# Weights' maxima over partitions by a transpose and a diagonal product, in the setup of an attention kernel

## Chip, cores and metric

One core of one Trainium2 chip runs the whole kernel. The metric is the time of one execution in microseconds (us), the median of several runs. The profile is one further execution, with the span of the core and every instruction's start.

## What is computed

```
xn = layernorm(x, g_in)                      # x: 2 x 2048 x 512
q  = (xn @ Wq) * 64**-0.5                    # 16 heads of 64
k, v = split(xn @ Wkv)                       # one shared head of 64
k, v = [null_k; k], [null_v; v]              # from cond, one null key
sim = q k^T + [null_bias; bias]              # bias: 16 x 2048 x 2048
sim = where(causal or mask, -max, sim)
out = layernorm(softmax(sim) v @ Wo, g_out)
result = x + out
```

All arrays are float32. The kernel holds each operand as two float16 halves (high and low) and sums three products of halves. So that the halves stay in range, each weight matrix is scaled by a factor made from its largest absolute value, which has to be known on all partitions before the first half is made.

## The kernel before

The 2048 rows are handled in 16 tiles t of 128, each with 16 heads and 2 batch rows. The loop over t (scores, bias, exponential, transposes, product with the values) begins at about 70 us. Ahead of it stands a setup, which this text is about. Every engine runs its own list of instructions in the order of the program; semaphores are all that orders one engine against another.

- **SP** loads x, then the query weights in four pieces (L463), the key and value weights and the output weights. It loads x's second tile when TensorE has transposed the first, and the bias when `weights_ready` and `product_ready` say that the query weights were read for the last time.
- **VectorE** (block.vector, L1305 on) clears small tiles, fills row 64 of `qb` with a constant, for both halves of the buffer (L1307), makes the mask row (L1150), and takes x's mean and variance (`moments_x`). `weight_maxes` takes each partition's largest absolute value: four maxima over `wq32` (L1073), then `wkv32` multiplied by the input gain in four pieces (L1079) and its maxima (L1062), and the product L1084, which hands over with `maxes_ready`. Then it normalises x (`norm_x`, L1188). `scales` waits for `allmax_ready`, makes the scales (L1067 on), hands the square to GpSimd with `square_ready` (L1097), scales `nv` twice (L1102, L1103), waits for `root_ready` and makes `gq` (L1105 to L1107), which releases ScalarE with `scales_ready`. After that come the low halves of x and of the weights (L1054).
- **GpSimd** (block.gpsimd, L546 on) makes the identity, turns x's variance into 1/std (`x_std`, L555 and L556), multiplies three pieces of `wq32` with the null key (`null_product`, L664), reduces the maxima over the partitions (`over_partitions`, L658), takes the square root (L673), makes the fourth product, and reduces the null columns' maxima (`over_partitions(2, 14, 16)`), ahead of `x_std(1)`. A third reduction, for the output weights, comes later.
- **TensorE** transposes normalised x (L746) and waits for the weights; then come eight query units, the keys and the values of tile 0 (L727). **ScalarE** takes the transposes as high halves (L908), then waits for `scales_ready` and makes the weights' high halves (L984).
- `values_low` on VectorE, ahead of the values, uses the second reduction (L1067 at 61 us).

```
def over_partitions(n, a, e):
    eng.wait_ge(maxes_ready, n)
    nc.gpsimd.partition_all_reduce(allmax[:, a:e], maxes[:, a:e], P, ABSMAX).then_inc(allmax_ready, 1)
```

## Time and profile before

| | us |
|---|---|
| median of 3 runs (lowest, highest) | 1933.34 (1931.27, 1933.92) |
| profiled execution | 1927.51 |
| its span on the core | 1925.5 |
| TensorE busy, share of the span | 1727.5, 90% |
| VectorE | 1641.6, 85% |
| ScalarE | 1396.7, 73% |
| GpSimd | 881.1, 46% |

A row of a timeline gives start, duration, engine, line, operation, the tile written and those read, the shape (partitions x elements) and how many instructions it merges; in brackets, how long the engine was idle before it and what ended the wait ("issue": nothing that the profile shows). DVE is VectorE, ACT ScalarE, POOL GpSimd, PE TensorE, PEld its weight loads. Spans of GpSimd's instructions are rough. The tables of busy time by stretch tell where the engines work at once and where one waits for the next.

### The profile page before, as it was taken

What the parts mean: (1) busy time and instruction counts of PE and PEld (TensorE: products, weight loads), DVE (VectorE), ACT (ScalarE), POOL (GpSimd) and SP (SyncE); (2) the same over time, 40 slices, a digit from 0 to 9 for tenths busy, and PEclk for the clock granted to TensorE, in tenths of its full rate; (3) what the DMA queues carried; (4) which work ended last, traced back from release to release, by engine and by line L of the source; (5) the groups of instructions that cost most, each with busy time, mean ns of one, the idle gap of its engine ahead of it and who ended that gap; (6) DMA issues with size and microseconds to landing.
All of it is one profiled execution on the core that took longest, in us unless ns stands there. A gap on an engine that the chain in (4) does not pass through costs nothing.

```text
span 1925.5 us, 60082 instructions
## 1 busy us (share of the span) xinstructions
PE 1727.5 (90%) x22928; PEld 1367.8 (71%) x22928; DVE 1641.6 (85%) x4346; ACT 1396.7 (73%) x2893; POOL 881.1 (46%) x1261
## 2 busy tenths in 40 slices
PE   1689998898989998998998999999999998999997
PEld 1477776777778776776766767777777776776775
DVE  7787887888888978888888888898899888989986
ACT  2486776677777767777777777777778777778784
POOL 2164343232323216676565655564464444446444
PEclk9799999999999999999999999999999999999999
DMA  3132333232322318878768778776768566666662
GB/s 127 34 89 79 89 90 96 70 100 75 107 80 92 109 59 163 168 166 183 167 150 184 162 168 163 159 175 153 154 155 169 146 154 153 141 159 158 166 158 65
DMA packets 324830, 251.96 MB, mean 131 GB/s; under 512 B 276225, under 2 KB 282881, under 8 KB 321538
## 3 DMA queue, kind: packets, MB, share of 16 engines
q1 hardware_dynamic: 322464, 239.39, 51.8%
q10 hardware_dynamic: 2082, 8.73, 2.2%
q8 instruction: 184, 3.01, 0.6%
q14 instruction: 100, 0.82, 0.1%
HBM read 164.18 MB, written 8.39 MB: 90 GB/s over the span
## 4 chain that ended last, share of the span: by engine, by line
PE 60%; DVE 18%; issue 10%; ACT 9%; DMA 1%; POOL 1%; DVEq 0%; POOLq 0%; ACTq 0%
PE tp L727 16%; PE tp L820 12%; DVE ps L1294 8%; PE sp L808 7%; PE sp L810 6%; PE op L844 5%; PE op L848 4%; PE op L846 4%; ACT ps L958 4%; DVE ptl L1054 3%; DVE qa L1054 2%; PE tp L808 2%; ACT pth L908 2%; PE tp L810 2%; ACT qa L908 2%
## 5 line engine op out<-in xcount | busy, mean ns | idle before, releaser
L908 ACT ACTIVATE pth<-tp 128x512 f16<-128x512 f32 (+3 forms) x1024 | 519.6, 513 | 274.3 <-PE tp L820 248.3
L1054 DVE SCALAR_TENSOR_TENSOR ptl<-tp,pth 128x512 f16<-128x512 f32 (+3 forms) x1024 | 599.3, 586 | 5.8 <-ACT pth L908 5.1
L820 PE MATMUL tp<-ident,ps 128*128 128x128 f32 x3328 | 546.7, 277 | 25.5 <-ACT ps L958 19.9
L958 ACT ACTIVATE ps<-ps,lifted 128x1152 f32<-128x1152 f32 (+7 forms) x256 | 417.4, 1630 | 8.3
L820 PEld LDWEIGHTS tp<-ident,ps 128*128 128x128 f32 x3328 | 378.0, 141 | 43.5 <-DVE ptl L1054 22.7
L844 PE MATMUL op<-v,pth 128*128 128x64 f16 x3328 | 394.5, 193 | 5.6 <-DVE ptl L1054 5.2
L844 PEld LDWEIGHTS op<-v,pth 128*128 128x128 f16 x3328 | 307.4, 98 | 129.5 <-DVE ptl L1054 65.0
L808 PE MATMUL sp<-k,qa 128*128 128x512 f16 (+3 forms) x985 | 348.5, 354 | 53.1 <-DVE rowmin L1294 51.2
L848 PE MATMUL op<-v,ptl 128*128 128x64 f16 x3328 | 391.6, 193 | 0.0
L846 PE MATMUL op<-v,pth 128*128 128x64 f16 x3328 | 390.9, 192 | 0.0
L652 POOL CAST hl<-ps 128x512 f16<-128x512 f32 x256 | 156.5, 611 | 492.3 <-ACT ps L958 492.0
L1294 DVE CUSTOM_DVE_ANT_0 ps<-sp,bs,rowmin 128x512 f32<-128x512 f32 (+3 forms) x515 | 339.9, 660 | 43.5 <-DVE rowmin L1294 29.7
L810 PE MATMUL sp<-k,qb 65*128 65x512 f16 (+3 forms) x985 | 349.6, 355 | 0.0
L1294 DVE CUSTOM_DVE_ANT_0 ps<-sp,bs,nsn 128x512 f32<-128x512 f32 (+3 forms) x470 | 323.5, 689 | 29.6 <-PE sp L810 17.3
L846 PEld LDWEIGHTS op<-v,pth 128*128 128x128 f16 x3328 | 301.7, 98 | 65.7 <-issue 0.6
L653 POOL TENSOR_TENSOR hl<-ps,hl 128x512 f16<-128x512 f32 x256 | 296.8, 1159 | 21.1
L848 PEld LDWEIGHTS op<-v,ptl 128*128 128x128 f16 x3328 | 299.4, 98 | 0.0
L958 ACT ACTIVATE ps<-ps,rowmin 128x128 f32<-128x128 f32 (+7 forms) x256 | 197.0, 770 | 1.0 <-DVE rowmin L1294 1.0
L1294 DVE CUSTOM_DVE_ANT_0 ps<-tp,bs,rowmin 128x512 f32<-128x512 f32 (+3 forms) x253 | 155.3, 614 | 9.9 <-DVE rowmin L1294 7.2
L1054 DVE SCALAR_TENSOR_TENSOR qa<-tp,qa 64x256 f16<-64x256 f32 x256 | 108.3, 423 | 57.2 <-ACT qa L908 53.6
L727 PE MATMUL tp<-xth,wqh 128*128 128x256 f16 x512 | 141.5, 276 | 17.0 <-DVE wql L1054 16.6
L808 PEld LDWEIGHTS sp<-k,qa 128*128 128x128 f16 x985 | 97.1, 99 | 81.7 <-DVE rowmin L1294 76.4
(142 smaller groups left out, 3507.6 us busy)
## 6 DMA issues: line engine op xcount, KB each, us to landing
bs<-in_fside_16xSxS SPq DMA_DIRECT2D x16, 1024.0 KB, 5.3
bs<-in_fside_16xSxS SPq DMA_DIRECT2D x16, 960.0 KB, 5.2
bs<-in_fside_16xSxS SPq DMA_DIRECT2D x16, 896.0 KB, 5.1
bs<-in_fside_16xSxS SPq DMA_DIRECT2D x16, 832.0 KB, 5.8
bs<-in_fside_16xSxS SPq DMA_DIRECT2D x16, 768.0 KB, 5.0
bs<-in_fside_16xSxS SPq DMA_DIRECT2D x16, 704.0 KB, 5.0
bs<-in_fside_16xSxS SPq DMA_DIRECT2D x16, 640.0 KB, 4.7
bs<-in_fside_16xSxS SPq DMA_DIRECT2D x16, 576.0 KB, 4.5
```

Of the source, the lines that this page charges most:

```text
L653: nc.gpsimd.tensor_tensor(low, p, high, ALU.subtract).then_inc(split_ready, 1)
L727: ins = nc.tensor.matmul(dst, a, m, start=i == 0, stop=i == len(pairs) - 1, skip_group_check=True)
L808: nc.tensor.matmul(dst, qa[:, t % 2, h, b, :], k1[:, b, a:e], start=True, stop=False, skip_group_check=True)
L810: nc.tensor.matmul(dst, qb[0:DH + 1, t % 2, h, b, :], k2[0:DH + 1, b, a:e], start=False, stop=True, skip_group_check=True).then_inc(scores ...
L820: ins = nc.tensor.transpose(unit_bank(n)[:, i * P:(i + 1) * P], ps[:, row % ROWS, kb * P:(kb + 1) * P], ident[:, :])
L844: nc.tensor.matmul(dst, ph[:, a], v[:, kb, b, 0, :], start=at == 0 and i == 0, stop=False, skip_group_check=True)
L846: nc.tensor.matmul(dst, ph[:, a], v[:, kb, b, 1, :], start=False, stop=False, skip_group_check=True)
L848: ins = nc.tensor.matmul(dst, pl[:, a], v[:, kb, b, 0, :], start=False, stop=last and kb == keys(step)[-1], skip_group_check=True)
L908: return nc.scalar.activation(dst, src, ACT.Copy, scale=scale)
L958: nc.scalar.activation(ps[:, row % ROWS, 0:(t + 1) * P], ps[:, row % ROWS, 0:(t + 1) * P], ACT.Exp, bias=most, scale=-1.0, accum_out=rsum[ ...
L1054: return nc.vector.scalar_tensor_tensor(out=dst, in0=src, scalar=scale, in1=hi_half, op0=ALU.mult, op1=ALU.subtract)
L1294: nc.vector.tensor_tensor_reduce(ps[:, row % ROWS, a:e], piece_bank(q)[:, 0:e - a], bias_row(t, h, a, e), -1.0, least, ALU.add, ALU.min, r ...
```

## The change

- The first two reductions over partitions leave GpSimd. TensorE transposes the maxima into PSUM (`op`, unused so far), VectorE reduces each row there, multiplies the identity with the result (a diagonal), and TensorE multiplies a matrix of ones with it, so that every partition gets all maxima, which VectorE then reads in PSUM. The third reduction stays on GpSimd.
- GpSimd makes the ones and fills the row of `qb`: half 0 ahead of `x_std(0)`, half 1 behind the fourth product, ahead of `x_std(1)`. VectorE no longer fills it. TensorE waits for `ones_ready` ahead of the first scores of tiles 0 and 1; the mask row has a semaphore of its own.
- ScalarE multiplies `wkv32` by the gain, behind its two evictions of x; VectorE waits for `wkv_ready`.
- VectorE normalises x between the second and the third maximum of the query weights.

```diff
+        ones = pt[:, 0, 0:2, :].rearrange("p a q -> p (a q)").bitcast(F32)
+        diagonal = pt[:, 1, 0, 0:32].bitcast(F32)
+        largest_of = pt[:, 2, 0, 0:2].bitcast(F32)
...
@@ gpsimd
             eng.wait_ge(ident_ready, 1)
+            link(nc.gpsimd.memset(ones[0:MAXES, :], 1.0))
+            nc.gpsimd.memset(qb[DH:DH + 1, 0, :, :, :], MASK_ONE).then_inc(ones_ready, 1)
+            eng.wait_ge(ones_ready, 1)
...
             for c in range(C - 1):
                 null_product(c)
-            over_partitions(1, 0, 14)
             far = eng.to_reg(-FAR)
             eng.wait_ge(square_ready, 1)
             nc.gpsimd.tensor_tensor(sc[:, 2:3], sc[:, 1:2], powers[:, 0:1], ALU.pow).then_inc(root_ready, 1)
             eng.wait_ge(root_ready, 1)
             null_product(C - 1)
-            over_partitions(2, 14, 16)
+            eng.wait_ge(product_ready, C)
+            nc.gpsimd.memset(qb[DH:DH + 1, 1, :, :, :], MASK_ONE).then_inc(ones_ready, 1)
+            eng.wait_ge(ones_ready, 2)
             x_std(1)
@@ tensor
+            def over_partitions(n, a, e):
+                scratch = op[:, :, :].rearrange("p r d -> p (r d)")
+                eng.wait_ge(maxes_ready, n)
+                nc.tensor.transpose(scratch[0:e - a, 0:P], maxes[:, a:e], ident[:, :]).then_inc(turned_maxes, 1)
+                eng.wait_ge(diagonal_ready, n)
+                nc.tensor.matmul(scratch[:, a:e], ones[0:e - a, :], diagonal[0:e - a, 0:e - a], start=True, stop=True,
+                                 skip_group_check=True).then_inc(allmax_ready, 1)
             for kind, i in PROLOGUE:
+                if (kind, i) == ("q", 0):
+                    eng.wait_ge(ones_ready, 1)
+                    over_partitions(1, 0, 14)
+                if kind == "v":
+                    over_partitions(2, 14, 16)
                 other(0, kind, i, 0, COST[kind])
@@ scalar
+            def wkv_scaled():
+                eng.wait_ge(small_in, 16 * 3)
+                eng.wait_ge(wkv_in, 16)
+                for c in range(C):
+                    nc.scalar.activation(wkv32[:, c, :], wkv32[:, c, :], ACT.Copy, scale=gcol[:, c:c + 1]
+                                         ).then_inc(wkv_ready, 1)
             for kind, i in PROLOGUE:
                 if (kind, i) == ("q", 0):
+                    wkv_scaled()
                     weights_high()
@@ vector
             def weight_maxes():
                 for c in range(C):
+                    if c == 2:
+                        norm_x(0)
                     eng.wait_ge(wq_in[c], 16)
...
-                eng.wait_ge(wkv_in, 16)
-
-                for c in range(C):
-                    ins = nc.vector.tensor_scalar(wkv32[:, c, :], wkv32[:, c, :], gcol[:, c:c + 1], None, ALU.mult)
-                link(ins)
+                eng.wait_ge(wkv_ready, C)
...
+            def to_all(n, a, e):
+                scratch = op[:, :, :].rearrange("p r d -> p (r d)")
+                eng.wait_ge(turned_maxes, n)
+                link(nc.vector.tensor_reduce(largest_of[0:e - a, :], scratch[0:e - a, 0:P], AX_X, ALU.max,
+                                             apply_absolute_value=True))
+                nc.vector.tensor_scalar(diagonal[0:e - a, 0:e - a], ident[0:e - a, 0:e - a], largest_of[0:e - a, :],
+                                        None, ALU.mult).then_inc(diagonal_ready, 1)
+                eng.wait_ge(allmax_ready, n)
+                return scratch[:, a:e]
...
             def values_low():
-                eng.wait_ge(allmax_ready, 2)
-                of_all(col(13), allmax[:, 14:16])
+                of_all(col(13), to_all(2, 14, 16))
...
-            nc.vector.memset(qb[DH:DH + 1, :, :, :, :], MASK_ONE)
             mask_row()
             moments_x(0)
             weight_maxes()
-            norm_x(0)
-            scales()
+            found = to_all(1, 0, 14)
+            scales(found)
```

The order of GpSimd's instructions from the identity on, before. Rows with "ISA" at L550, L658, L673 and L555 are calls that set up GpSimd's program, and L658's second row is the reduction itself; `hl` holds the maxima and `sc` the scales.

```order
L550 AFFINE_SELECT ident<-ident 128x128 [waits pool_link]
L555 TENSOR_SCALAR xst<-xst 128x2 [waits xvar_ready,ident_ready]
L556 TENSOR_TENSOR xst<-xst,powers 128x2 [waits pool_link]
L664 TENSOR_TENSOR att<-bs,ps 128x1024 [waits wq_in0,nk_in]
L664 TENSOR_TENSOR att<-bs,ps 128x1024 [waits wq_in1]
L664 TENSOR_TENSOR att<-bs,ps 128x1024 [waits wq_in2]
L658 ISA
L658 ISA hl<-hl 128x14 [waits maxes_ready]
L673 ISA
L673 TENSOR_TENSOR sc<-sc,powers 128x1 [waits square_ready]
L664 TENSOR_TENSOR att<-bs,ps 128x1024 [waits wq_in3,root_ready]
L658 ISA
```

The same stretch of GpSimd with the change (line numbers of the changed kernel).

```order
L558 AFFINE_SELECT ident<-ident 128x128 [waits pool_link]
L561 MEMSET pt 14x128 [waits ident_ready]
L562 MEMSET qb 1x4096 [waits pool_link]
L566 TENSOR_SCALAR xst<-xst 128x2 [waits xvar_ready,ones_ready]
L567 TENSOR_TENSOR xst<-xst,powers 128x2 [waits pool_link]
L675 TENSOR_TENSOR att<-bs,ps 128x1024 [waits wq_in0,nk_in]
L675 TENSOR_TENSOR att<-bs,ps 128x1024 [waits wq_in1]
L675 TENSOR_TENSOR att<-bs,ps 128x1024 [waits wq_in2]
L683 TENSOR_TENSOR sc<-sc,powers 128x1 [waits square_ready]
L675 TENSOR_TENSOR att<-bs,ps 128x1024 [waits wq_in3,root_ready]
L687 MEMSET qb 1x4096 [waits product_ready]
L566 TENSOR_SCALAR xst<-xst 128x2 [waits xvar_ready,ones_ready]
```

The calls and the reduction are gone from between the products and the root; two fills have come, one ahead of the first variance and one right behind the fourth product.

VectorE with the change, from the query weights' maxima to the first use of the reduced maxima (`bs` holds the query weights, `ps` the key weights, `op` is PSUM).

```order
L1110 TENSOR_REDUCE hl<-bs 128x1 [waits wq_in1]
L1230 TENSOR_SCALAR xin<-xin,xst 128x512 [waits xstd_ready]
L1230 TENSOR_SCALAR xin<-xin,xst 128x512
L1110 TENSOR_REDUCE hl<-bs 128x1 [waits wq_in2]
L1110 TENSOR_REDUCE hl<-bs 128x1 [waits wq_in3]
L1097 TENSOR_REDUCE hl<-ps 128x1 [waits wkv_ready,small_in]
L1097 TENSOR_REDUCE hl<-ps 128x1
L1097 TENSOR_REDUCE hl<-nv 128x1
L1117 TENSOR_TENSOR hl<-hl,gcol 128x8 [waits dve_link]
L1126 TENSOR_REDUCE pt<-op 14x1 [waits turned_maxes]
L1128 TENSOR_SCALAR pt<-ident,pt 14x14 [waits dve_link]
L1102 TENSOR_REDUCE sc<-op 128x1 [waits allmax_ready]
```

Before, the normalisation stood behind the last row but three, the four scalings in the place of the wait for `wkv_ready`, and the two rows ahead of the last weren't there.

ScalarE with the change, from its table load on.

```order
L935 ACT_TABLE_LOAD
L935 ACTIVATE xth<-tp 128x4x128 [waits unit_full] x2
L1010 ACTIVATE ps<-ps,gcol 128x128 [waits wkv_in,small_in]
L1010 ACTIVATE ps<-ps,gcol 128x128 x3
L1018 ACTIVATE wqh<-bs,gq 128x512 [waits scales_ready]
L1018 ACTIVATE wqh<-bs,gq 128x512 x7
```

The four scalings have come between the evictions of x and the weights' high halves, so that they wait for both transposes of x.

## Rows read from the trace of the kernel before

**Rows 1.** Busy time by stretch: start:end, length, PE, PEld, DVE, ACT, POOL, clock, DMA

```profile
0.00:40.00 40.00, 1.94 (x8) 1.57 (x8) 27.26 (x39) 3.92 (x6) 12.04 (x17) 1.00 0.42 146
```

**Rows 2.** Timeline of DVE, 0 to 30 us

```profile
2.76 6.88 DVE L1307 MEMSET qb<- 1x8192 f16 x1 [1.74 <-issue]
9.66 2.28 DVE L1150 TENSOR_SCALAR k<-y 1x4096 f16<-1x4096 uint8 x1
...
13.59 4.56 DVE L1073 TENSOR_REDUCE hl<-bs 128x1 f32<-128x1024 f32 x4
18.07 4.23 DVE L1079 TENSOR_SCALAR ps<-ps,gcol 128x128 f32<-128x128 f32 x4
22.34 0.74 DVE L1062 TENSOR_REDUCE hl<-ps 128x1 f32<-128x256 f32 x2
...
23.25 0.17 DVE L1084 TENSOR_TENSOR hl<-hl,gcol 128x8 f32<-128x8 f32 x1
23.33 1.00 DVE L1188 TENSOR_SCALAR xin<-xin,xst 128x512 f32<-128x512 f32 x2
28.07 0.16 DVE L1067 TENSOR_REDUCE sc<-hl 128x1 f32<-128x8 f32 x1 [3.74 <-POOL hl L658]
```

**Rows 3.** Timeline of POOL, 0 to 40 us

```profile
0.85 0.10 POOL L548 MEMSET powers<- 128x1 f32 x1
0.88 0.20 POOL L549 MEMSET ident<- 128x128 f32 x1
1.39 0.29 POOL L550 TENSOR_SCALAR_AFFINE_SELECT ident<-ident 128x128 f32<-128x128 f32 x1 [0.30 <-POOL ident L549]
...
14.89 6.94 POOL L664 TENSOR_TENSOR att<-bs,ps 128x1024 f32<-128x1024 f32 x3
27.59 0.44 POOL L658 PARTITION_ALL_REDUCE hl<-hl  x1 [5.76 <-issue]
35.50 0.59 POOL L673 TENSOR_TENSOR sc<-sc,powers 128x1 f32<-128x1 f32 x1 [7.46 <-issue]
36.16 2.34 POOL L664 TENSOR_TENSOR att<-bs,ps 128x1024 f32<-128x1024 f32 x1
```

**Rows 4.** Timeline of DVE, 29 to 39 us

```profile
29.05 0.21 DVE L1097 TENSOR_SCALAR sc<-sc 128x1 f32<-128x1 f32 x1
...
29.80 0.25 DVE L1102 TENSOR_SCALAR nv<-nv,sc 128x64 f32<-128x64 f32 x1
30.09 0.20 DVE L1103 TENSOR_SCALAR nv<-nv 128x64 f32<-128x64 f32 x1
...
36.51 2.02 DVE L1107 TENSOR_SCALAR gq<-gcol,sc 128x4 f32<-128x4 f32 x1
```

**Rows 5.** L1079 and L1188 by instruction: ns min/median/max, first and last start, forms

```profile
L1079 DVE TENSOR_SCALAR ps<-ps,gcol x4: 273/910/2375, 18.1 to 22.0; 128x128 f32<-128x128 f32 x4
...
L1188 DVE TENSOR_SCALAR xin<-xin,xst x32: 534/541/1351, 23.3 to 1494.8; 128x512 f32<-128x512 f32 x32
```

**Rows 6.** Loads of the query weights: the issues on SP, and their landing

```profile
L463 SPq DMA_DIRECT2D bs<-in_L_cond_Wq x4: 424/464/674, 1.3 to 2.8; - x4
...
DMA to landing us min/median/max: 6.4/7.8/9.4
```

**Rows 7.** Timeline of PE and ACT: x's transposes and the second eviction; two scalings

```profile
24.02 1.94 PE L746 MATMUL tp<-ident,xin 128*128 128x128 f32 x8 [24.02 <-DVE xin L1188]
25.99 0.60 ACT L908 ACTIVATE xth<-tp 128x512 f16<-128x512 f32 x1 [0.26 <-PE tp L746]
...
43.48 0.89 ACT L908 ACTIVATE wkh<-ps,sc 128x256 f16<-128x256 f32 x2
```

**Rows 8.** Timeline of PE at 70.6 us: one f32 transpose by itself

```profile
70.64 0.45 PE L820 MATMUL tp<-ident,ps 128*128 128x128 f32 x1
```

**Rows 9.** Timeline of DVE at 61 us: the second reduction's first use

```profile
60.81 0.42 DVE L1054 SCALAR_TENSOR_TENSOR k<-tp,k 64x256 f16<-64x256 f32 x1
61.15 0.14 DVE L1067 TENSOR_REDUCE sc<-hl 128x1 f32<-128x2 f32 x1
```

More of the change, by code:

```diff
@@ L37 @@
 WIDE_FROM = 8
+MAXES = 14
 HALVES = 3
@@ L147, in cond_attention @@
         ones_ready = sem("ones_ready")
+        mask_ready = sem("mask_ready")
+        wkv_ready = sem("wkv_ready")
+        turned_maxes = sem("turned_maxes")
+        diagonal_ready = sem("diagonal_ready")
         maxes_ready = sem("maxes_ready")
@@ L855, in queries_ready @@
                     eng.wait_ge(qb_first, 16)
-                    eng.wait_ge(ones_ready, 1)
+                    eng.wait_ge(mask_ready, 1)
                 else:
                     eng.wait_ge(qb_in, 16 * (t + 1))
+                if t < 2:
+                    eng.wait_ge(ones_ready, t + 1)
                 eng.wait_ge(is_free(t, "k", 0), number[t, "k", 0] + 1)
+            def over_partitions(n, a, e):
[5 more added lines that the diff above has]
+                                 skip_group_check=True).then_inc(allmax_ready, 1)
             eng.wait_ge(ident_ready, 1)
             for kind, i in PROLOGUE:
+                if (kind, i) == ("q", 0):
[3 more added lines that the diff above has]
+                    over_partitions(2, 14, 16)
                 other(0, kind, i, 0, COST[kind])
@@ L1087, in weight_maxes, with scales @@
                                         ).then_inc(maxes_ready, 1)
-            def scales():
-                eng.wait_ge(allmax_ready, 1)
-                of_all(sc[:, 9:10], allmax[:, 0:8])
-                of_all(sc[:, 10:13], allmax[:, 8:14].rearrange("p (k e) -> p k e", e=2))
+            def to_all(n, a, e):
[7 more added lines that the diff above has]
+                return scratch[:, a:e]
+            def scales(found):
+                of_all(sc[:, 9:10], found[:, 0:8])
+                of_all(sc[:, 10:13], found[:, 8:14].rearrange("p (k e) -> p k e", e=2))
                 aq, ak, av, anv = (col(k) for k in range(9, 13))
@@ L1150, in mask_row @@
                 nc.vector.tensor_scalar(k2[DH:DH + 1, :, :], mask8[DH:DH + 1, :, :], -1.0, MASK_FAR, ALU.add, ALU.mult
-                                        ).then_inc(ones_ready, 1)
+                                        ).then_inc(mask_ready, 1)
             def wo_maxes(k):
```

## The prediction, on record before the changed kernel ran

> **What bounds the kernel now.** I read first the busy times by stretch [rows 1]: in the first 40 us TensorE is busy for 1.94 us and VectorE for 27.26, so this stretch is a serial setup in which VectorE and GpSimd hand work to each other, and whatever shortens it moves everything behind it. The change lies in it and at one place at 61 us; the loop from 70 us on keeps its instructions. Then I read the two engines' timelines side by side.
>
> VectorE [rows 2] first fills a row of qb. Its row begins at 2.76 behind 1.74 us in which it waited for nothing; 1.74 + 6.88 us for 8192 elements is 1.05 ns each, so I take the fill to run from 1.02 to 9.64. The mask row ends at 11.94, the first maximum begins at 13.59, and the last of the key scaling ends at 22.30. The maxima are handed over at 23.42, the end of L1084, and the answer is used at 28.07: 4.65 us, in which the reduction itself takes 0.44 [rows 3]. GpSimd stands idle for 5.76 us before the reduction and for 7.46 behind it, both put down to nothing that the profile shows: GpSimd pays some 6 us for going over to the reduction and as much for going back. So the square root, asked for at 29.26 (end of L1097 [rows 4]), begins at 35.50.
>
> The third thing to see is a lock between the two engines. The four scalings of the key weights are equal, yet take 273 to 2375 ns [rows 5], because GpSimd's 2.34 us products run beside them [rows 3]; L1107, on four columns, takes 2.02 us and ends at 38.53, with the last product at 38.50 [rows 3, 4]. So a VectorE TENSOR_SCALAR on several f32 columns of SBUF waits until GpSimd's instruction ends. L1188 is such a one: mostly 541 ns, 1351 at most [rows 5]. The maxima L1073, 1.14 us each beside the same products, are not held up.
>
> **The change part by part.** Times are of the profiled execution, in us from the span's start. L1107's end, 38.53, gates all that follows.
>
> 1. The fill leaves VectorE, and GpSimd fills half of it before the first variances. GpSimd is ready at 1.68 [rows 3]; the small matrix of ones and two waits take it to some 2.2. The fill's price is not shown. GpSimd's MEMSET rows give 0.10 us for one column and 0.20 for 128, so 0.79 ns each and 3.3 us for 4096; VectorE's own fill gives 1.05 ns, 4.3 us; the affine select, 0.29 us for 128, gives 2.26 ns, 9.3 us. I take 3.3, the same operation on the same engine, and keep 9.3 as an end; below it a fill that holds nothing up (a rival). The mask row is a TENSOR_SCALAR too and handles two elements in 1.1 ns, so I let it wait for the fill: 5.5 + 2.28 = 7.8, where it was 11.94. From the mask row's end to the first product took 2.95 us; the same gives 10.75 for 14.89: **4.1 us gained**.
>
> 2. From the first product to the maxima. Before: 23.42 - 14.89 = 8.5. Now two maxima end at 7.8 + 1.65 + 2.3 = 11.75 (the query weights' pieces are there by 12.2: last issue 2.8, longest landing 9.4 [rows 6]). Normalising x comes next, and it meets the products: the first half waits until the first product ends (13.1) and takes 0.54, the second until the second ends (16.0), and ends at 16.55. Two maxima go on to 18.85. ScalarE's scalings stand behind both evictions of x on its queue: 16.55, plus four transposes (1.94/8 each, 1.1 with the way there), plus 0.63 for the eviction [rows 7], plus four scalings at some 0.3 (twice the columns took 0.45 [rows 7]) gives 19.5. So VectorE waits 0.6 us for key weights it used to scale itself; with 1.1 for the last maxima the hand-over is at 20.6, 9.85 behind the first product: **1.3 us lost**.
>
> 3. Over the partitions: transpose (0.12 to get there, 0.03 and 0.45 as for one f32 transpose [rows 8]), reduction of 128 columns 0.3, diagonal 0.2, to TensorE and back with a small f32 product 0.5, hops: 1.7 us for 4.65 (1.4 to 2.3): **2.95 us gained**. L1067 then starts at 22.3, and the square is ready 1.19 us later as before, at 23.5.
>
> 4. From the square to L1107's end, before 9.27 us. GpSimd no longer goes over and back, so the root (0.59) runs at once and ends at 24.3. But then things meet that were apart. L1102 (64 columns, 0.55 us behind the square) waits for the root; L1103 comes behind the last product, which starts as soon as the root is there, and waits for its 2.34 us, to 26.7. VectorE still has two tiny instructions ahead of L1107's work, some 0.6 us in all, while GpSimd goes straight to the second fill: it holds the pair from 26.8 to 30.1, and L1107 ends at 30.2. That is 6.7 for 9.27: **2.6 us gained** where the wait that went was 6.2 us. What is late next is the fill.
>
> 5. The second spread, for the null columns. Its reduction was hidden before: VectorE is busy up to 61.15 and uses the answer at once [rows 9]. Now VectorE itself reduces, makes the diagonal and waits for TensorE there: **1.0 us lost** (0.8 to 1.5, item 3 less its transpose). GpSimd's way back, also gone, had ended before its result was wanted. Nothing else on the queues moves: SP's loads wait on transposes, products and weights that move along.
>
> Sum: 4.1 - 1.3 + 2.95 + 2.6 - 1.0 = 7.35 us. The profiled execution took 1927.51 (span 1925.5) and would take 1920.2; the median of the runs shown, 1933.34, lies 5.8 above it, and less 7.3 it is **1926.0 us**. About 0.2%, 3.9 us, is what a measurement can tell from no change.
>
> **The Trainium skill against the rows.** Every scaling that met a GpSimd product waited [rows 5], but no row has a fill beside a VectorE scaling. The Trainium skill (SBUF — State Buffer, Who interferes with whom) states that a VectorE instruction in a 2-port mode and a GpSimd instruction share a port pair, and the one that issues second waits for the whole of the first; by it the fill holds the mask row and L1107, as forecast. The same section says that two SBUF inputs meet only a GpSimd instruction that reads, so the low halves of the weights would run beside the fill.
>
> The Trainium skill (GPSIMD Engine Reference, Engine selection) gives reductions over partitions to GpSimd. By the reduction's bare row that is right, 0.44 us [rows 3] against my 1.7; the idle time around it decides otherwise.
>
> **The rivals.**
> - *The fill holds nothing up.* Then the mask row starts when the mask lands, within the 4.9 us that the profile gives x; the first product starts up to 2.6 us sooner, and L1107 ends behind the last product alone, 2.8 us sooner. Time 1920.7; where only the second holds, 1923.2. For it: no row shows a fill holding anything. Against: each GpSimd instruction that a scaling met did.
> - *The fill is slow; slower than before.* Each us over 3.3 costs 2 us, at the mask row and at L1107. At 6.95 us nothing is left; at the affine select's rate, 9.3 us, it is 1938.0. For it: one partition of 128 has work. Against: the MEMSET rows.
> - *The way back stays.* If the root still waited some 6 us, item 4 gives nothing and the time is 1928.6. GpSimd's order has no call between the affine select and the root, which speaks against it.
> - *Reduction by GpSimd is the better one*: the gain of item 3 would be a loss of 1.3 us if the 4.65 were not idle time around the reduction. Time 1930.2. The rows show the idle time.
> - *The loop takes the gain back*, because something else sets its start: 1933. Its loads follow the weights, so little speaks for it.
>
> **How the numbers follow.** Forecast (fill of 3 to 5 us that holds both): 0.50, of which 0.09 lies within 3.9 us. Fill that holds one or none: 0.28. Fill of 5 to 7 us, or the way back stays, or item 3 loses: 0.14, two thirds of it within 3.9. Gain taken back: 0.04. Slower fill: 0.04. That makes faster 0.74, same 0.22, slower 0.04. The range goes from 1919.5, the unhindered case less a us of other errors, to 1931.5, a fill of 6 us; it leaves out the slowest fills and the gain taken back.
>
> **What would show it.** No idle time before the root; the fills' rows and whether the mask row, L1103's and L1107's successors are long; the start of the first product (10.75), the hand-over (20.6), L1107's end (30.2), and about 1.0 us between the null columns' reduction and its use. A first wqh before 27 or behind 33 makes items 1 and 4 wrong; a first wqh at 30 with no gain in the time makes the claim wrong that the setup is serial.

## The result, and the profile after

The changed kernel takes 1922.78 us, the median of 6 runs (1921.68 to 1926.67); the kernel before took 1931.18 beside it (6 runs, 1924.9 to 1933.92). The ratio is 0.996, with a 95% interval of 0.9945 to 0.9974: 8.4 us faster, between 5.0 and 10.6.

The profiled execution has a span of 1922.2 us. That is only 3.3 below the 1925.5 of before, because the profiled execution of before (1927.51) lies 3.7 below the median of its own runs, and that of the change (1924.14) 1.4 above. What the change moved is better read inside the span. Where the setup ends and the loop begins, VectorE adds the first bias tile; this is that row in the timeline of VectorE before, and then with the change.

```profile
69.62 0.34 DVE L1294 CUSTOM_DVE_ANT_0 ps<-sp,bs,nsn 128x128 f32<-128x128 f32 x1
```

```profile
61.48 0.34 DVE L1336 CUSTOM_DVE_ANT_0 ps<-sp,bs,nsn 128x128 f32<-128x128 f32 x1
```

The loop starts 8.14 us sooner, and the medians differ by 8.4. The rest of the timeline of VectorE with the change answers to [rows 2, 4, 9].

```profile
2.29 5.36 DVE L1192 TENSOR_SCALAR k<-y 1x4096 f16<-1x4096 uint8 x1 [1.27 <-DMA y<-in_mask_BxS_bk]
...
9.30 2.31 DVE L1110 TENSOR_REDUCE hl<-bs 128x1 f32<-128x1024 f32 x2
11.53 4.18 DVE L1230 TENSOR_SCALAR xin<-xin,xst 128x512 f32<-128x512 f32 x2
15.63 2.33 DVE L1110 TENSOR_REDUCE hl<-bs 128x1 f32<-128x1024 f32 x2
18.78 0.74 DVE L1097 TENSOR_REDUCE hl<-ps 128x1 f32<-128x256 f32 x2 [0.82 <-ACT ps L1010]
...
19.68 0.17 DVE L1117 TENSOR_TENSOR hl<-hl,gcol 128x8 f32<-128x8 f32 x1
20.41 0.28 DVE L1126 TENSOR_REDUCE pt<-op 14x1 f32<-14x128 f32 x1 [0.56 <-PE op L878]
20.72 0.22 DVE L1128 TENSOR_SCALAR pt<-ident,pt 14x14 f32<-14x14 f32 x1
21.64 0.17 DVE L1102 TENSOR_REDUCE sc<-op 128x1 f32<-128x8 f32 x1 [0.70 <-PE op L880]
...
22.63 0.21 DVE L1140 TENSOR_SCALAR sc<-sc 128x1 f32<-128x1 f32 x1
...
23.39 0.25 DVE L1145 TENSOR_SCALAR nv<-nv,sc 128x64 f32<-128x64 f32 x1
23.68 2.26 DVE L1146 TENSOR_SCALAR nv<-nv 128x64 f32<-128x64 f32 x1
...
26.23 3.25 DVE L1150 TENSOR_SCALAR gq<-gcol,sc 128x4 f32<-128x4 f32 x1
26.37 3.11 DVE L1089 SCALAR_TENSOR_TENSOR xtl<-tp,xth 128x512 f16<-128x512 f32 x2
30.27 5.39 DVE L1089 SCALAR_TENSOR_TENSOR wql<-bs,gq,wqh 128x512 f16<-128x512 f32 x8 [0.79 <-ACT wqh L1018]
```

GpSimd's timeline with the change answers to [rows 3].

```profile
1.99 3.50 POOL L562 MEMSET qb<- 1x4096 f16 x1
...
10.60 7.33 POOL L675 TENSOR_TENSOR att<-bs,ps 128x1024 f32<-128x1024 f32 x3
22.92 0.55 POOL L683 TENSOR_TENSOR sc<-sc,powers 128x1 f32<-128x1 f32 x1 [5.00 <-DVE sc L1140]
23.55 2.34 POOL L675 TENSOR_TENSOR att<-bs,ps 128x1024 f32<-128x1024 f32 x1
25.95 3.50 POOL L687 MEMSET qb<- 1x4096 f16 x1
```

Read the two together. The mask row starts when its load lands, at 2.29, inside the first fill, and takes 5.36 us where it took 2.28 [rows 2]: it ends 2.16 us behind the fill, so it stood still until the fill was done. The normalising (L1230) takes 4.18 beside the products, for 1.00 alone. The maxima are handed over at 19.85 and used at 21.64. The root begins 0.08 us behind the square, where GpSimd had been 7.46 us on its way. Then two instructions on VectorE are long again: L1146 ends 0.05 us behind the fourth product, and `gq` (L1150) 0.03 us behind the second fill. `gq` ends at 29.48 for 38.53 before, and the second fill is what ends last. The first scaling of `nv` (L1145) keeps its 0.25 us, but the root's row overlaps it by 0.08 us only. The low halves of x (`xtl`) have rows that begin while `gq` waits and end with it, so the low halves of the weights (`wql`) start 0.79 us behind `gq`, as soon as ScalarE has made the first high half. Before, `xtl` came behind `gq`, and `wql` began 1.11 us behind it (39.64).

The second spread, at the place of [rows 9], in VectorE's timeline:

```profile
51.80 0.27 DVE L1126 TENSOR_REDUCE pt<-op 2x1 f32<-2x128 f32 x1
52.10 0.21 DVE L1128 TENSOR_SCALAR pt<-ident,pt 2x2 f32<-2x2 f32 x1
52.99 0.16 DVE L1102 TENSOR_REDUCE sc<-op 128x1 f32<-128x2 f32 x1 [0.68 <-PE op L880]
```

### The profile page after: what moved, and what is told of

Read it like the earlier page. It is cut to its first block, busy times and chain, and to the rows that moved or that the text cites. A ratio compares the mean times of both kernels' runs of the same rounds, so it can differ in the third digit from the quotient of the medians.

```text
span 1922.2 us, 60095 instructions
## 1 busy us (share of the span) xinstructions
PE 1733.6 (90%) x22934; PEld 1370.3 (71%) x22934; DVE 1640.0 (85%) x4345; ACT 1399.0 (73%) x2897; POOL 889.2 (46%) x1262
## 4 chain that ended last, share of the span: by engine, by line
PE 59%; DVE 20%; ACT 9%; issue 9%; DMA 2%; POOL 1%; DVEq 0%; POOLq 0%; ACTq 0%
PE tp L739 16%; PE tp L832 12%; DVE ps L1336 8%; PE sp L820 7%; PE sp L822 6%; PE op L856 5%; PE op L860 4%; PE op L858 4%; ACT ps L985 4%; DVE ptl L1089 3%; DVE qa L1089 2%; ACT pth L935 2%; PE tp L820 2%; ACT qa L935 2%; PE tp L822 2%
## 5 line engine op out<-in xcount | busy, mean ns | idle before, releaser
L587 POOL TENSOR_SCALAR_AFFINE_SELECT bs<-bs 128x128 f32<-128x128 f32 x256 | 76.3, 300 | 166.2 <-DMA bs<-in_fside_16xSxS 164.3
```

## The experiments

Every kernel was timed against the kernel before on the same chip. "First addition" is the start of that first bias addition, "setup gain" 69.62 less that, "time gain" the difference of the medians; all in us.

| kernel | ratio, 95% interval | time gain | `gq`'s end | first addition | setup gain |
|---|---|---|---|---|---|
| the change | 0.996 (0.9945 to 0.9974) | 8.40 | 29.48 | 61.48 | 8.14 |
| 1 again | 0.9965 (0.9952 to 0.9977) | 6.08 | 29.46 | 61.87 | 7.75 |
| 2 reductions on GpSimd | 0.997 (0.9958 to 0.9982) | 5.11 | 35.16 | 66.24 | 3.38 |
| 3 reductions alone | 0.9961 (0.9948 to 0.9975) | 7.25 | 32.24 | 64.53 | 5.09 |
| 4 fills alone | 0.9961 (0.9945 to 0.9976) | 7.34 | 33.22 | 64.68 | 4.94 |
| 5 second fill later | 0.9939 (0.9925 to 0.9953) | 11.47 | 26.45 | 58.76 | 10.86 |
| 6 both fills later | 0.9943 (0.993 to 0.9955) | 10.65 | 26.14 | 58.88 | 10.74 |
| 7 fourth product early | 0.9922 (0.9906 to 0.9937) | 13.99 | 24.24 | 56.83 | 12.79 |
| 8 key scaling first | 0.9929 (0.9914 to 0.9944) | 13.33 | 23.32 | 55.62 | 14.00 |
| 9 products behind normalising | 0.9931 (0.9914 to 0.9947) | 12.92 | 24.10 | 56.86 | 12.76 |
| 10 two products and two | 0.9931 (0.9917 to 0.9945) | 13.27 | 21.97 | 55.85 | 13.77 |
| 11 fills between products | 0.9908 (0.9891 to 0.9924) | 17.47 | 20.78 | 53.52 | 16.10 |

The theory is the prediction's: the setup is serial, so that a microsecond in it is one of the time; the way over to the reduction and back was idle time of GpSimd; and the fills hold VectorE by the lock.

### 1. The change again

No edit.

> The changed kernel unaltered, as the mark for the others. Readings: the end of the instruction that makes gq (29.48 us in the changed kernel's profile, 38.53 before) and the start of the first bias addition of the loop (61.48 and 69.62). Theory (the setup is serial, and its 8.1 us pass on to the end): the same two readings within 0.3 us, and a time 7 to 9 us under the kernel before on the same chip. Rival (part of the measured difference is the loop's own spread from execution to execution, the setup's gain being partly taken back): the same readings, but a difference of 5 us or less.

Measured: 6.08 us, interval of the ratio 0.9952 to 0.9977, which is 4.4 to 9.3 us. By itself this lies between the two expectations, and its interval reaches into both. `gq` ends where it did (29.46), but the first addition starts 0.39 later than in the first profile, where 0.3 at most was expected. This arises in the query units: TensorE's products stand 0.21 us apart up to 39.0 us, where in the first profile they come to 0.11 at 36.7, and VectorE waits 0.45 us (39.24) for an eviction of a query unit, for which it did not wait there. Experiments 4, 6, 7, 9, 10 and 11 have the same wait (0.29 to 0.45), so first additions compare to some 0.4 us only.

What decides is the whole table: over the twelve rows the time gain exceeds the setup gain by 0.58 on average and by -1.7 to +2.4 in single rows, with setup gains from 3.4 to 16.1. No row shows that the loop takes the gain back; whether it takes a tenth of it, the scatter of the rows can't tell.

### 2 and 3. The reductions, out of the change and alone

The change with the first two reductions on GpSimd again, everything else left:

```diff
@@ gpsimd
             for c in range(C - 1):
                 null_product(c)
+            over_partitions(1, 0, 14)
...
             eng.wait_ge(ones_ready, 2)
+            over_partitions(2, 14, 16)
             x_std(1)
@@ vector
-            found = to_all(1, 0, 14)
+            eng.wait_ge(allmax_ready, 1)
+            found = allmax
```

> The change with its two reductions over partitions put back on GpSimd; fills, key scaling and the earlier normalising stay. Theory (GpSimd's going over to the reduction takes some 5.7 us from the end of its third product, and its way back some 7.4 us from the end of the reduction, whatever VectorE does meanwhile): maxima handed over at 19.9 as in the change, but their use only at 24.2, the root at 31.5, gq ends at 34.5, first bias addition at 65.6, 4 us better than before and 4 worse than the change. Rival (the reductions' move is all that counts, the other parts are worth nothing): gq at 38.5, first addition at 69.6, the time of before.

And the kernel before with only the reductions moved to TensorE; fills, normalising and key scaling stay on VectorE where they were.

> The kernel before with only the two reductions moved to the transpose and the diagonal; VectorE fills qb's row, scales the key weights and normalises x behind the maxima as before. Theory: hand-over at 23.4 as before, but TensorE first finishes the transposes of x (26.0), so the spread maxima are used at 27.7 instead of 28.1; the root comes 0.1 us behind the square; L1103's successor waits for the last product; no fill stands before gq, which ends at 32.6; second spread costs 1.0 to 1.2 us; first bias addition at 64.6, 5 us better than before. Rival (the gap before the reduction is the greater loss, as it was booked in the prediction): use at 25.1, gq at 30.0, first addition at 62.

GpSimd's timeline of experiment 2 has both idle times back:

```profile
24.04 0.44 POOL L669 PARTITION_ALL_REDUCE hl<-hl  x1 [6.13 <-issue]
...
32.13 0.59 POOL L684 TENSOR_TENSOR sc<-sc,powers 128x1 f32<-128x1 f32 x1 [7.65 <-issue]
```

The maxima are used at 24.51 (24.2 expected), the root starts at 32.13 (31.5), the first addition at 66.24 (65.6): the theory's order, 0.6 us late, because both ways were a little longer than in [rows 3]. Against experiment 1 on the same chip the reductions on GpSimd cost 4.37 us of setup (66.24 - 61.87; 4.76 against the change's first profile) and the difference of the medians is 0.97; each of the two time gains is known to some 2.4 us (4.4 to 9.3 and 3.5 to 8.1), so this pair doesn't tell how much of the 4.37 comes through, and the table has to. In experiment 3 (use at 27.42 for 27.7, `gq` at 32.24 for 32.6, first addition at 64.53 for 64.6) the reductions alone give 5.09 us of setup and 7.25 of time. In its VectorE timeline the long one is the second scaling of `nv`, and `gq` is short, as no fill follows the product:

```profile
27.42 0.17 DVE L1095 TENSOR_REDUCE sc<-op 128x1 f32<-128x8 f32 x1 [0.69 <-PE op L874]
...
29.45 2.26 DVE L1141 TENSOR_SCALAR nv<-nv 128x64 f32<-128x64 f32 x1
...
32.01 0.23 DVE L1145 TENSOR_SCALAR gq<-gcol,sc 128x4 f32<-128x4 f32 x1
```

### 4. The fills alone

The kernel before with the two fills on GpSimd at the change's places, and nothing else:

```diff
@@ gpsimd
             eng.wait_ge(ident_ready, 1)
+            nc.gpsimd.memset(qb[DH:DH + 1, 0, :, :, :], MASK_ONE).then_inc(ones_ready, 1)
+            eng.wait_ge(ones_ready, 1)
...
             null_product(C - 1)
+            eng.wait_ge(product_ready, C)
+            nc.gpsimd.memset(qb[DH:DH + 1, 1, :, :, :], MASK_ONE).then_inc(ones_ready, 1)
+            eng.wait_ge(ones_ready, 2)
             over_partitions(2, 14, 16)
@@ vector
-            nc.vector.memset(qb[DH:DH + 1, :, :, :, :], MASK_ONE)
```

The mask row has a semaphore of its own, and TensorE waits for the fills, as in the change.

> The kernel before with only the two fills of qb's row moved to GpSimd (half 0 ahead of the first variance, half 1 behind the fourth product). Theory: mask row ends at 7.65, first product at 10.6, hand-over at 19.1, and all that follows 4.3 us sooner: use at 23.8, gq ends at 34.3 (it already waits when the last product ends, so it goes ahead of the second fill), first bias addition at 65.3. Rival (whichever waits first does not matter, and the second fill holds gq): gq at 37.8, first addition at 68.9.

The mask row runs from 2.21 to 7.38, the first product starts at 10.34 for 14.89, and the 4.55 us stay to the hand-over (18.86 for 23.42) and to the first addition (4.94): 64.68, where 65.3 was expected. `gq` ends at 33.22 (34.3 expected), ahead of the second fill, which starts at 33.26 there: GpSimd's way back comes ahead of the root, and the fourth product is what holds `gq`. So the fill on `gq` is new only where the reductions have gone as well. The two parts alone give 5.09 and 4.94 us of setup, 10.03 together; the change, with both, gives 8.14.

### 5. The second fill, later

```diff
             eng.wait_ge(product_ready, C)
+            eng.wait_ge(scales_ready, 1)
             nc.gpsimd.memset(qb[DH:DH + 1, 1, :, :, :], MASK_ONE).then_inc(ones_ready, 1)
```

> The changed kernel, with GpSimd waiting for the scales before its second fill, so that gq comes ahead of it. Theory (the fill holds the pair that gq's instruction needs, 3.5 us): gq's row falls from 3.25 to some 0.2 us, gq ends at 26.4, first bias addition at 58.4, 3.1 us sooner. The low halves of the query weights, with two SBUF inputs, run beside the fill and stay at 0.73 us each. Rival (gq is long for another reason, or the low halves wait for the fill instead): gq ends at 29.5 or the first low half is long, first addition at 61.5.

The timeline of VectorE, and then of GpSimd:

```profile
26.22 0.23 DVE L1151 TENSOR_SCALAR gq<-gcol,sc 128x4 f32<-128x4 f32 x1
27.56 5.38 DVE L1090 SCALAR_TENSOR_TENSOR wql<-bs,gq,wqh 128x512 f16<-128x512 f32 x8
```

```profile
26.57 3.50 POOL L688 MEMSET qb<- 1x4096 f16 x1 [0.69 <-DVE gq L1151]
```

`gq` takes 0.23 us where it took 3.25, and the first addition starts at 58.76 for 58.4 expected: the second fill cost the change 2.7 us at the first addition and 3.0 at `gq`; the 0.3 between them is what the change had saved by `xtl` beside the waiting `gq`. The low halves `wql` run beside the same fill in 5.38 us; in the change, where no fill ran beside them, their eight took 5.39. They read two tiles of SBUF, and they don't wait. That is what the Trainium skill states (SBUF — State Buffer, Who interferes with whom) of an instruction with two SBUF inputs and a GpSimd instruction that only writes, and here the trace agrees.

### 6. Both fills later

```diff
@@ gpsimd
-            link(nc.gpsimd.memset(ones[0:MAXES, :], 1.0))
-            nc.gpsimd.memset(qb[DH:DH + 1, 0, :, :, :], MASK_ONE).then_inc(ones_ready, 1)
-            eng.wait_ge(ones_ready, 1)
+            nc.gpsimd.memset(ones[0:MAXES, :], 1.0).then_inc(ident_ready, 1)
+            eng.wait_ge(ident_ready, 2)
...
             eng.wait_ge(product_ready, C)
+            eng.wait_ge(scales_ready, 1)
+            nc.gpsimd.memset(qb[DH:DH + 1, 0, :, :, :], MASK_ONE).then_inc(ones_ready, 1)
             nc.gpsimd.memset(qb[DH:DH + 1, 1, :, :, :], MASK_ONE).then_inc(ones_ready, 1)
```

TensorE's spread waits for `ident_ready` 2 in the place of `ones_ready` 1.

> The changed kernel with both fills behind the scales; only the small matrix of ones is made at the start. Theory (the first fill costs the mask row 3.1 us, the second gq 3.1 us): the mask row runs from 2.3 to 4.6, the variances wait for x (4.9 us), the first product starts at 7.9, the hand-over is at 17.8, gq ends at 24.4 and the first bias addition starts at 56.4, 5.1 us sooner than the change. Rival (the start is bound by the loads of x and of the weights, so the first fill is hidden): as with the second fill alone, gq at 26.4, first addition at 58.4.

This missed. The first addition starts at 58.88, where the theory said 56.4 and the rival 58.4. It came out near the rival's number, but only in part by the rival's way. VectorE, then GpSimd, then GpSimd's second product by itself:

```profile
2.30 2.29 DVE L1193 TENSOR_SCALAR k<-y 1x4096 f16<-1x4096 uint8 x1 [1.28 <-DMA y<-in_mask_BxS_bk]
...
9.26 1.22 DVE L1111 TENSOR_REDUCE hl<-bs 128x1 f32<-128x1024 f32 x1 [0.18 <-DMA bs<-in_L_cond_Wq]
10.40 4.98 DVE L1231 TENSOR_SCALAR xin<-xin,xst 128x512 f32<-128x512 f32 x2
```

```profile
7.97 7.13 POOL L674 TENSOR_TENSOR att<-bs,ps 128x1024 f32<-128x1024 f32 x3
```

```profile
10.28 2.34 POOL L674 TENSOR_TENSOR att<-bs,ps 128x1024 f32<-128x1024 f32 x1
```

The mask row is 2.29 us again, so the first fill does hold it, and the first product starts 2.63 us sooner than in the change. But VectorE's two maxima now wait for their pieces of the weights (the second at 9.26), as the rival had it, and the normalising comes up at 10.40, only 1.13 sooner than in the change. The second product had begun 0.12 us ahead of it, at 10.28, so its two halves waited for nearly two whole products, 4.98 us to 15.38, where the change had it end at 15.71. Of the 2.63 us by which the products start sooner, the loads take 1.50 and the longer wait at the lock 0.80; the hand-over (19.53) is 0.32 sooner.

### 7. The fourth product ahead of the root

Experiment 6, with the fourth product where only the wait for the square had been:

```diff
-            for c in range(C - 1):
+            for c in range(C):
                 null_product(c)
...
             eng.wait_ge(root_ready, 1)
-            null_product(C - 1)
```

> As with both fills later, and the fourth product ahead of the square root. Theory: the second scaling of nv falls from 2.26 to 0.2 us and gq follows the root by 0.6 us, 2 us sooner; but the fourth product (15.0 to 17.3, behind the third) holds nothing that VectorE wants then, unless it reaches the diagonal at 18.7: gq at 22.3, first bias addition at 54.3. Rival (the fourth product then holds the normalising or the diagonal instead, and the 2 us come back): first addition at 56.4.

The second scaling of `nv` takes 0.20 us, and `gq` ends at 24.24, 1.90 sooner than in experiment 6 where 2.1 was expected; the first addition moves by 2.05. The absolute numbers (22.3 and 54.3) missed by what experiment 6 had missed.

### 8. The key weights scaled first

Experiment 7, with ScalarE's four scalings ahead of its evictions of x:

```diff
@@ scalar
+            wkv_scaled()
             for kind, i in PROLOGUE:
                 if (kind, i) == ("q", 0):
-                    wkv_scaled()
                     weights_high()
```

> As the one before, and ScalarE scales the key weights as soon as they are there, ahead of its two evictions of x. Theory (the scalings wait only for the normalised x's way through TensorE): scaled at 14.9, the maxima no longer wait, hand-over at 17.0 against 17.8, so first bias addition 0.8 us sooner, 53.5; the diagonal may now meet the fourth product and lose 0.5 of it. Rival: no gain, since the key weights land at 13.5 and VectorE comes to them later anyway.

The hand-over moves from 19.70 to 18.78, 0.92 us for 0.8 expected, and `gq`'s end by as much. The first addition moves from 56.83 to 55.62, 1.21 us; the 0.29 more is experiment 7's wait for a query eviction, which is missing here. The time doesn't tell the two apart (13.33 and 13.99 us gained). ScalarE's timeline, and then VectorE's maxima of the key weights:

```profile
13.80 1.28 ACT L1010 ACT_TABLE_LOAD   x1 [13.80 <-DMA ps<-in_L_cond_Wkv]
15.09 1.28 ACT L1010 ACTIVATE ps<-ps,gcol 128x128 f32<-128x128 f32 x4
```

```profile
17.73 0.73 DVE L1097 TENSOR_REDUCE hl<-ps 128x1 f32<-128x256 f32 x2
```

The load of ScalarE's table now stands behind the wait for the key weights; in the change it ran at 4.24, when ScalarE had nothing else to do. Its 1.28 us cost nothing here: the key weights are scaled at 16.37, and VectorE comes to them at 17.73 without a wait, since the normalising still waits for two products (4.99 us).

### 9. The products behind the normalising

Experiment 6, with one wait more on GpSimd:

```diff
             eng.wait_ge(nk_in, 16)
+            eng.wait_ge(xn_ready, B)
```

> As with both fills later, and GpSimd begins its products only when x is normalised. Open after that run: the hand-over came at 19.5 and not at 17.8, since the normalising began at 10.40 behind a product that had just started and took 4.98 us for its two halves. Theory (the lock takes back what the first fill's move gave): the normalising takes 1.05 us, the first product starts at 11.5, the maxima wait for the key weights on ScalarE (14.8) and are handed over at 15.9; then the diagonal meets the third product and waits for its end, 18.5, so the maxima are used at 19.5 (21.3 there), gq ends at 24.3, first bias addition at 57.1 against 58.9. Rival (the normalising is slow because its inputs are, whatever GpSimd does): 4.98 us again, first addition at 58.9.

This tests what experiment 6 had left: that the collision of the normalising with the products, not the length of the maxima, kept the gain. VectorE, then GpSimd:

```profile
10.47 1.00 DVE L1232 TENSOR_SCALAR xin<-xin,xst 128x512 f32<-128x512 f32 x2
...
15.95 0.34 DVE L1119 TENSOR_TENSOR hl<-hl,gcol 128x8 f32<-128x8 f32 x1
...
17.16 1.43 DVE L1130 TENSOR_SCALAR pt<-ident,pt 14x14 f32<-14x14 f32 x1
```

```profile
11.61 6.96 POOL L675 TENSOR_TENSOR att<-bs,ps 128x1024 f32<-128x1024 f32 x3 [3.47 <-DVE xin L1232]
```

GpSimd's second product by itself:

```profile
13.92 2.34 POOL L675 TENSOR_TENSOR att<-bs,ps 128x1024 f32<-128x1024 f32 x1
```

The products start 3.64 us later than in experiment 6 and the maxima are handed over 3.24 sooner, at 16.29 (15.9 expected); the use is at 19.28 (19.5), `gq` ends at 24.10 (24.3), the first addition starts at 56.86 (57.1). The product with the gain (L1119) came up inside the second product and ended 0.03 us behind it, 0.34 us for 0.17. The diagonal (1.43 us for 0.22) waits for the third product.

### 10 and 11. Two products, then two

Experiment 10 joins 8 and 9 and makes only two products ahead of the root; the other two and both fills come behind it, the products first.

> Key scaling first on ScalarE, two products behind the normalising, the other two and both fills behind the low halves of the weights, so that no GpSimd instruction stands beside a scaling of VectorE's that is on the path. Theory: hand-over at 15.9, diagonal without a wait, use at 17.7, square at 18.9, root at once, gq ends at 20.5, first bias addition at 52.8, 16.8 us sooner than before and 8.7 sooner than the change; time 16 us or more under the kernel before. Rival (the late products now hold the low halves or the null columns, or the loads of the weights bind the start): first addition at 55 or later.

It missed at two places: the hand-over came at 17.43 for 15.9, as the table load stood behind ScalarE's wait once more (13.67, 1.28 us), and here VectorE had to wait for the scaled weights (2.69 us, to 16.35); and the fills, now late, met the scaling of the null columns, in VectorE's timeline:

```profile
39.19 1.94 DVE L1176 TENSOR_SCALAR ps<-ps,gcol 128x16 f32<-128x16 f32 x4
```

Those four take 0.65 us where no fill runs. So the first addition started at 55.85 for 52.8. Experiment 11 leaves ScalarE as the change has it and puts both fills between the two pairs of products:

```diff
@@ gpsimd, behind experiment 9
-            for c in range(C - 1):
+            for c in range(2):
                 null_product(c)
...
             eng.wait_ge(root_ready, 1)
-            null_product(C - 1)
-            eng.wait_ge(product_ready, C)
             eng.wait_ge(scales_ready, 1)
             nc.gpsimd.memset(qb[DH:DH + 1, 0, :, :, :], MASK_ONE).then_inc(ones_ready, 1)
             nc.gpsimd.memset(qb[DH:DH + 1, 1, :, :, :], MASK_ONE).then_inc(ones_ready, 1)
+            eng.wait_ge(ones_ready, 2)
+            eng.wait_ge(weights_ready, 3)
+            for c in range(2, C):
+                null_product(c)
+            eng.wait_ge(product_ready, C)
```

> Two products behind the normalising; both fills as soon as the scales are there, the last two products behind the low halves of the key weights; ScalarE evicts x ahead of the key scaling as in the change. Open after the run before: there the hand-over came at 17.4 (a table load of 1.28 us stood behind ScalarE's wait for the key weights) and a scaling of the null columns met a fill (1.94 us for 0.65), so gq ended at 22.0 and the first bias addition at 55.9. Theory (these two are all that was missing): table load early as in the change, hand-over at 16.2, use at 18.0, gq ends at 20.8, null columns' scaling 0.65, first bias addition at 53.2, 16.4 us sooner than before and 8.3 sooner than the change. Rival (the low halves of the weights wait for the fills, or the null columns for the late products): gq at 20.8, but first addition at 55 or later.

Hand-over at 16.24 (16.2 expected), `gq`'s end at 20.78 (20.8), the first addition at 53.52 (53.2). VectorE, then GpSimd:

```profile
18.03 0.17 DVE L1107 TENSOR_REDUCE sc<-op 128x1 f32<-128x8 f32 x1 [0.70 <-PE op L885]
...
20.55 0.23 DVE L1155 TENSOR_SCALAR gq<-gcol,sc 128x4 f32<-128x4 f32 x1
...
38.16 0.65 DVE L1178 TENSOR_SCALAR ps<-ps,gcol 128x16 f32<-128x16 f32 x4
```

```profile
11.56 4.65 POOL L675 TENSOR_TENSOR att<-bs,ps 128x1024 f32<-128x1024 f32 x2 [3.91 <-DVE xin L1235]
...
20.90 3.50 POOL L686 MEMSET qb<- 1x4096 f16 x1 [1.04 <-DVE gq L1155]
24.35 3.50 POOL L687 MEMSET qb<- 1x4096 f16 x1
28.19 4.66 POOL L675 TENSOR_TENSOR att<-bs,ps 128x1024 f32<-128x1024 f32 x2 [0.34 <-POOL qb L687]
```

Neither the diagonal nor `gq` nor the null columns is held by GpSimd any more. It gains 17.47 us over the kernel before (0.9908, 0.9891 to 0.9924), and its loop starts 8.0 us sooner than the change's: the largest gain of these versions, though its interval overlaps that of experiment 7.

## Why the prediction was right, and where it was not

**What bounds it: shown.** The first 70 us are a serial setup, and the claim was that they move everything behind them. The table bears it out from 3.4 to 16.1 us of setup, to 2.4 us in the single row; the rival that the loop takes the gain back is out.

**Item 1, the first fill.** The forecast was a fill of 3.3 us and a lock that holds the mask row; the fill took 3.50, and the mask row ends at 7.65 for 7.8. The first product starts at 10.60 for 10.75, a gain of 4.29 for 4.1. That the fill causes it is shown by experiment 6, where the mask row has 2.29 us without it. But what it cost the change was not the 3.1 us by which the row was longer: without the fill the hand-over came only 0.32 sooner. The rival that let the first product start up to 2.6 us sooner had the start right (2.63 in experiment 6), and was wrong that the end would follow: the loads of the weights and the normalising's wait for two products took it.

**Item 2, to the hand-over: mis-sized.** 9.25 us for 9.85, a loss of 0.72 for 1.3. The forecast let the normalising hold the next product as the products held it, so that the second half would end at 16.55. The rows have 15.71, and three products in 7.33 us for 6.94 [rows 3]: the products gave way by 0.39 only. A half of the normalising ends 0.28 us behind the product that it waits for, where 0.54 was put down. The order on ScalarE and VectorE's wait for it were as forecast (0.82 us for 0.6).

**Item 3, the spread.** 1.79 us for 1.7, a gain of 2.86 for 2.95. The rival that GpSimd is the better place for a reduction is out: in experiment 2 the going over took 6.13 us and the way back 7.65 around a reduction of 0.44. The rule of the Trainium skill (GPSIMD Engine Reference, Engine selection) fits that bare row; around the row the measurement decides, and it speaks for TensorE here. For the way there, the Trainium skill (GPSIMD Engine Reference, Instruction dispatch) states some 6 us for the first call to a freshly loaded kernel; the 5.62 to 6.13 us of idle time ahead of the reduction, in three kernels, agree. The way back took 6.85 to 7.65 us in the same three kernels. The 2.86 us need the normalising ahead of the maxima: in experiment 3, where it stays behind them, TensorE is still transposing x, and the use comes only 0.65 sooner (27.42 for 28.07).

**Item 4, from the square to `gq`.** 6.64 us for 6.7, a gain of 2.63 for 2.6, and the way back went, as GpSimd's order had said. The second scaling of `nv` waits for the fourth product and `gq` for the second fill: experiments 7 and 5, which take the one and the other away, gain 1.90 and 3.03 us at `gq`. One step failed: L1102 (L1145 with the change) was to wait for the root, and its row is as short as before (0.25). The root began 0.08 us behind the square, so the two overlap by 0.08 us only, and whether such a wait exists the row can't tell. It cost nothing, as the instruction behind it waits longer for the product anyway.

**Item 5, the second spread.** 1.19 us for 1.0.

**The sum.** 4.29 - 0.72 + 2.86 + 2.63 = 9.06 us at `gq` (9.05 between the rows), less 1.19 is 7.87 for 7.35; the first addition came 8.14 sooner. Item 2, less item 5, is most of the difference to the forecast. The 0.27 between 7.87 and 8.14 is a term that the forecast did not have: by its rows `xtl` was done when `gq` was, and `wql` follows `gq` by 0.79 us for 1.11, which is 0.32. The forecast of 1926.0 lies 3.2 us above the median: 2.2 come from the kernel before, whose median with the new runs is 1931.18 where the forecast started from 1933.34, and 0.8 from the setup; the last 0.2 is less than the medians tell. In the first rival, the time where only the second fill holds comes to 1923.4 by the sum, not 1923.2, which is the time where only the first holds.

**The lock.** The Trainium skill (SBUF — State Buffer, Who interferes with whom) says that the one that issues second waits for the whole of the first. For scalings over several columns the trace agrees, with a writing GpSimd instruction (5.36 and 3.25 us) as with a reading one (2.26). For two SBUF inputs beside a GpSimd product it agrees as well: the product with the gain (L1119 in experiment 9) came up late in a product that ended at 16.26, and itself ended at 16.29, 0.34 us for 0.17; in experiment 11 it took 0.24 and ended at 16.24, with the product at 16.21.

## What to carry to other kernels

An engine's idle time that the profile puts down to nothing, ahead of and behind one instruction, belongs to that instruction's price: 0.44 us of reduction took 13.7 us of GpSimd here [rows 3], of which 1.6 passed before the maxima were handed over, and four small instructions on two other engines replaced it. Work that is handed to GpSimd because it is idle still holds VectorE's scalings for its whole length, so it goes where VectorE runs reductions or nothing that is waited for; a fill may also stand beside instructions with two SBUF inputs, as in experiment 5. And a sooner start on one side of such a lock can be worth nothing: look at which of the two starts first at the next meeting, as one wait that starts the products 3.6 us later brought the hand-over 3.2 us forward.

## What was not expected of the hardware

- **Who starts first decides.** In experiment 6 the normalising came up 0.12 us behind the start of a product and waited for that product and the next; of a lead of 1.13 us at its start 0.33 was left at its end.
- **Behind an instruction that waits for a fill, work was done when it ended.** With the change the rows of `xtl` begin at 26.37, while `gq` waits for the fill to 29.48, and end with it, here and again in experiment 1. Before, where `gq` waited for a product, `xtl` began only as `gq` ended (38.44) and took 1.27 us. Why the two differ was not tested.
- **A scaling of one column is not held.** It takes 0.15 us beside the fill (L1149 with the change, at 26.04) while the next, on four columns, waits 3 us for the same fill.
- **A fill on one partition costs by its elements.** GpSimd took 3.50 us for 4096, 0.85 ns each; the step from 1 column to 128 had given 0.79 [rows 3]. The rival of a slow fill, from 6.95 us on, is out with it.
- **ScalarE's table load can stand behind a wait.** In the change it ran at 4.24, ten us ahead of the first activation. With the key scaling first it began only when the key weights had landed (13.80 and 13.67 in experiments 8 and 10), and in experiment 10, where VectorE was waiting for them, its 1.28 us fell on the path.
